# A gather ring of four sequences in place of two in an embedding, attention and mixture-of-experts kernel

**Profiler page.** The page is one execution under the profiler, slowest core; times in us unless marked ns, Lnnn a source line. Parts: engine busy times, 40 slices in busy tenths (PEclk is TensorE's granted clock), DMA queues, the critical chain, the costliest instruction groups (busy, mean ns, idle before and its releaser), DMA issues.

```text
span 2509.1 us, 42864 instructions
## 1 busy us (share of the span) xinstructions
PE 1468.5 (59%) x11377; PEld 1165.2 (46%) x11377; DVE 1375.7 (55%) x6253; ACT 704.7 (28%) x1474; POOL 1850.6 (74%) x1940
## 2 busy tenths in 40 slices
PE   4554567776666675777677777537566655554000
PEld 3443456555555554555565655436444434443000
DVE  5567666666665566666655666545653333333222
ACT  1111133333233332333333433213332222222000
POOL 6377777777677777777777777777777777777776
PEclk8777778888877877888888888768776776676555
DMA  6963346666537775665677878547788888887222
GB/s 239 381 248 137 97 121 190 176 181 181 152 114 222 229 207 170 194 180 174 189 229 229 248 228 238 164 122 234 210 250 256 249 246 241 239 248 206 69 71 62
DMA packets 570883, 490.53 MB, mean 195 GB/s; under 512 B 59793, under 2 KB 527506, under 8 KB 570642
## 3 DMA queue, kind: packets, MB, share of 16 engines
q1 hardware_dynamic: 509202, 361.85, 47.6%
q0 software_dynamic: 61440, 125.95, 17.6%
HBM read 298.81 MB, written 188.74 MB: 194 GB/s over the span
## 4 chain that ended last, share of the span: by engine, by line
POOL 44%; PE 18%; issue 17%; DVE 16%; DVEq 3%; DMA 1%; ACT 0%; POOLq 0%; SPq 0%
POOL y_got L507 28%; POOL x_dram L496 12%; POOL gath L483 4%; PE ps_b L945 3%; PE ps_u L1042 2%; PE ps_e L1008 2%; DVE xn L701 2%; PE ps_y L1052 1%; PE ps_a L970 1%; PE ps_x L907 1%; DVE stats L679 1%; PE ps_b L955 1%; DVE spent L855 1%; PE ps_a L907 1%; PE ps_b L977 1%
## 5 line engine op out<-in xcount | busy, mean ns | idle before, releaser
L496 POOL DMA_INDIRECT x_dram<-xn,idx x768 | 750.5, 977 | 290.6 <-issue 232.0
L507 POOL DMA_INDIRECT y_got<-y_dram,idx x768 | 728.4, 948 | 234.1 <-issue 233.5
L1042 PE MATMUL ps_u<-x_cols,w_exp 128*64 128x128 f32 x4352 | 388.7, 335 | 160.6 <-DVE hid L876 159.4
L867 DVE SCALAR_TENSOR_TENSOR acc<-y_got,weight,acc 128x128 f32<-128x128 f32 x768 | 270.8, 353 | 346.8 <-DMA y_got<-y_dram,idx 290.9
L483 POOL DMA_INDIRECT gath<-emb,ids x384 | 365.6, 952 | 118.2 <-issue 116.0
L1042 PEld LDWEIGHTS ps_u<-x_cols,w_exp 128*64 128x64 f32 x4352 | 308.1, 170 | 221.5 <-issue 212.6
L907 PE MATMUL ps_x<-ident,x_rows 128*128 128x128 f32 x1088 | 209.9, 326 | 280.3 <-DMA x_rows<-x_dram 279.7
L907 PEld LDWEIGHTS ps_x<-ident,x_rows 128*128 128x128 f32 x1088 | 152.3, 168 | 348.5 <-DMA x_rows<-x_dram 305.3
L541 ACT ACTIVATE x_cols<-ps_x 128x512 f32<-128x512 f32 x272 | 162.1, 596 | 415.6 <-PE ps_x L907 377.7
L876 DVE TENSOR_TENSOR hid<-gated,ps_u 128x256 f32<-128x256 f32 x272 | 113.6, 418 | 300.3 <-ACT gated L545 299.4
L1052 PE MATMUL ps_y<-w_exp,hid 64*128 64x128 f32 x2176 | 242.3, 352 | 0.8 <-ACT y_rows L555 0.8
(11 more groups left out here) (165 smaller groups left out, 2191.5 us busy)
## 6 DMA issues: line engine op xcount, KB each, us to landing
w_exp<-experts SPq DMA_DIRECT2D x1088, 128.0 KB
x_rows<-x_dram SPq DMA_DIRECT2D x272, 256.0 KB
y_dram<-y_rows SPq DMA_DIRECT2D x272, 256.0 KB
x_dram<-y_rows SPq DMA_DIRECT2D x12, 4096.0 KB, 27.6
x_dram<-xn,idx POOLq DMA_INDIRECT x768
y_got<-y_dram,idx POOLq DMA_INDIRECT x768
out<-res SPq DMA_DIRECT2D x32, 256.0 KB, 4.0
acc<-out SPq DMA_DIRECT2D x32, 256.0 KB, 4.6
```

What stands on the lines that cost most here:

```text
L496: pool.indirect_dma_start(x_dram[g % BUFS], bass.IndirectOffsetOnAxis(ap=idx[:, s, c, k:k + 1], axis=0), xn2[:, s % XN_RING, c, :], None). ...
L507: pool.indirect_dma_start(y_got[:, r % YG_RING, k, :], None, y_dram[g % BUFS][0:QUADS[g] * QUAD * P, :], bass.IndirectOffsetOnAxis(ap=idx[ ...
L867: last = dve.scalar_tensor_tensor(out=part, in0=y_got[:, r % YG_RING, k, :], scalar=weight[:, s, c, k:k + 1], in1=part, op0=ALU.mult, op1= ...
L1042: last = pe.matmul(ps_u[above, at], w_exp[:, q % W_RING, j, half * INTER:(half + 1) * INTER], chunk(x_cols[:, q % 2, :], j), start=True, s ...
```

**Starting point.**

| what | before |
|---|---|
| median of three runs | 2513.81 us |
| the profiled execution | 2510.8 us |
| its span | 2509.1 us |
| GpSimd (POOL) busy | 1850.6 us (74%) |
| TensorE (PE) busy | 1468.5 us (59%) |
| VectorE (DVE) busy | 1375.7 us (55%) |
| ScalarE (ACT) busy | 704.7 us (28%) |
| mean DMA rate | 195 GB/s |
| share of the chain that ended last: POOL, PE, issue, DVE | 44%, 18%, 17%, 16% |

**Computes.**

```python
h = einsum('bsk,dk->bsd', concat(ngram_embed(x, emb_2, 2), ngram_embed(x, emb_3, 3), ngram_embed(x, emb_4, 4)), proj_w) + proj_b
n = layernorm(h)
scores = (n @ q_w) @ (n @ k_w).T * decay_weights      # strictly causal
h = h + (scores @ (n @ v_w)) @ o_w.T * out_scale
n = layernorm(h)
top_vals, top_idx = top_k(n @ w_gate.T, 6)            # of 64 experts
comb = softmax(top_vals) placed at top_idx
routed = sum_e comb[e] * ((silu(n @ w1[e].T) * (n @ w3[e].T)) @ w2[e])
shared = (silu(n @ w_sg.T) * (n @ w_su.T)) @ w_sd.T
out = h + routed + shared
```

**Modification.** The buffer of gathered embeddings and its semaphores get four entries in place of two. Before the first round three sequences are gathered (0, 1 and 2), and round t gathers sequence t+3 in place of t+1.

```diff
--- before.py
+++ after.py
@@ -45,6 +45,7 @@
 SLOTS = 8
 XN_RING, RANK_RING, RES_RING, ACC_RING, YG_RING = 4, 2, 2, 4, 8
 X_RING, W_RING, Y_RING = 3, 4, 4
+GATH_RING = 4
 LAYOUTS = 2
 BUFS = 3
 ZERO_BLOCKS, ZERO_COLS = 64, 2 * QUAD * P
@@ -126,7 +127,7 @@
         tmp_i = sb("tmp_i", [P, P + 3], I32)
         dcol = sb("dcol", [P, 3])
 
-        gath = sb("gath", [P, 2, NGRAMS, CHUNKS, P])
+        gath = sb("gath", [P, GATH_RING, NGRAMS, CHUNKS, P])
         emb_t = sb("emb_t", [P, NGRAMS, SEQ_LEN])
         h1 = sb("h1", [P, CHUNKS, P])
         stats = sb("stats", [P, CHUNKS, 6])
@@ -245,7 +246,7 @@
         s_zero = sem("s_zero")
         s_zeroed = [sem(f"s_zeroed{par}") for par in range(BUFS)]
 
-        s_gath = [[sem(f"s_gath{par}{n}") for n in range(NGRAMS)] for par in range(2)]
+        s_gath = [[sem(f"s_gath{par}{n}") for n in range(NGRAMS)] for par in range(GATH_RING)]
         s_emb_ps = sem("s_emb_ps")
         s_emb_act = sem("s_emb_act")
         s_emb_dve = sem("s_emb_dve")
@@ -473,16 +474,16 @@
             pool.tensor_tensor(dcol[:, 2:3], dcol[:, 0:1], dcol[:, 1:2], ALU.pow).then_inc(s_pow, 1)
 
             def embed(s):
-                if s >= 2:
-                    pool.wait_ge(s_emb_ps, NGRAMS * (s - 1))
+                if s >= GATH_RING:
+                    pool.wait_ge(s_emb_ps, NGRAMS * (s - GATH_RING + 1))
                 for n in range(NGRAMS):
                     if s == 0:
                         pool.wait_ge(s_ids, n + 1)
                     for c in range(CHUNKS):
                         at = s * CHUNKS + c
-                        pool.indirect_dma_start(gath[:, s % 2, n, c, :], None, emb[n],
+                        pool.indirect_dma_start(gath[:, s % GATH_RING, n, c, :], None, emb[n],
                                                 bass.IndirectOffsetOnAxis(ap=ids[:, n, at:at + 1], axis=0)
-                                                ).then_inc(s_gath[s % 2][n], 16)
+                                                ).then_inc(s_gath[s % GATH_RING][n], 16)
 
             def send(s):
                 g = GROUP_OF[s]
@@ -520,9 +521,11 @@
             pool.affine_select(out=decay_mask, in_=decay_mask, compare_op=ALU.is_gt, fill=0.0,
                                base=0, pattern=[[-1, P]], channel_multiplier=1).then_inc(s_pow, 1)
 
+            for s in range(1, GATH_RING - 1):
+                embed(s)
             for t in range(ROUNDS):
-                if t + 1 < SEQS:
-                    embed(t + 1)
+                if t + GATH_RING - 1 < SEQS:
+                    embed(t + GATH_RING - 1)
                 for s in dispatch[t]:
                     send(s)
                 for s in combine[t]:
@@ -931,12 +934,12 @@
                     if s:
                         pe.wait_ge(s_h2, s)
                     for n, ps in enumerate((ps_a, ps_b)):
-                        pe.wait_ge(s_gath[s % 2][n], 16 * CHUNKS * (s // 2 + 1))
-                        transposes(ps, [gath[:, s % 2, n, c, :] for c in range(CHUNKS)], s_emb_ps)
+                        pe.wait_ge(s_gath[s % GATH_RING][n], 16 * CHUNKS * (s // GATH_RING + 1))
+                        transposes(ps, [gath[:, s % GATH_RING, n, c, :] for c in range(CHUNKS)], s_emb_ps)
                 if slot == 1:
                     pe.wait_ge(s_emb_act, 2 * s + 1)
-                    pe.wait_ge(s_gath[s % 2][2], 16 * CHUNKS * (s // 2 + 1))
-                    transposes(ps_a, [gath[:, s % 2, 2, c, :] for c in range(CHUNKS)], s_emb_ps)
+                    pe.wait_ge(s_gath[s % GATH_RING][2], 16 * CHUNKS * (s // GATH_RING + 1))
+                    transposes(ps_a, [gath[:, s % GATH_RING, 2, c, :] for c in range(CHUNKS)], s_emb_ps)
                 if slot == 2:
                     pe.wait_ge(s_emb_act, 2 * (s + 1))
                     pe.wait_ge(s_emb_dve, s + 1)
```

**Effect.** Run time went down by 1.2%.

The changed kernel takes 2483.24 us (median of 4 runs, 2482.23 to 2486.3) against 2513.64 us: a ratio of 0.9882 with a 95% interval from 0.9867 to 0.9897, 26 to 33 us less. The profiled execution has a span of 2481.7 us against 2509.1 us, 27.4 us less.

What follows compares the result with a forecast made beforehand. GpSimd's 1920 transfers, about 2425 us of the 2509 us span, were taken as the bound, so only its idle time could shrink. The sum was 2513.8 - 30 + 1 = 2485 us, range 2478 to 2500.

Steps and rivals of the forecast that it cites:

- What bounds the kernel: GpSimd: 1920 indirect transfers at 1.25 to 1.28 us, about 2425 of 2509 us; only its idle time can shrink.
- The gap and its filling: GpSimd's 33.90 us wait before the first send: 24 more gathers fill 30 us, about 4 remain, send stays at 109.3.
- When the gain arrives: Two rounds that used to carry the last two sequences' gathers: each 15 us shorter, the 30 us come back only there.
- The margin at the end: Send of sequence 30, 15 us behind its idx: margin expected to hold roughly, at most some 10 us lost.
- The sum's small term: The + 1 us in 2513.8 - 30 + 1 = 2485 us, given without saying what it stands for.
- The strongest other way: Extra gathers during x_dram clearing hold first send until about 145 us: 36 lost against 30 gained, about 2520; slower 0.05.
- The rival account: Theory B of the experiments: a gather ring of two couples GpSimd and TensorE too tightly; three buffers would give about 2484 us.

**Why the prediction was right.**

The cause, outright: GpSimd issues 1920 indirect transfers one after another at about 1.26 us each (2426 us in all, of 2509.1), and the kernel's time is that sum, some 25 us that hardly change, and whatever GpSimd waits for idx, the row places that VectorE writes and a send of rows needs. The change moved two sequences' gathers (24 transfers, 30 us) from rounds in which GpSimd was never idle into its 33.9 us wait before the first send. That wait fell to 4.09 us, GpSimd's summed wait for idx from 58.6 to 27.3 us, and the span from 2509.1 to 2481.7 us. The prediction gave 2485 us, in a range from 2478 to 2500; measured were 2483.24 us.

- **What bounds the kernel.** The prediction took the count of transfers times their spacing as the bound and let only idle time move. Over the kernels built for this, whose spans reach from 2464.6 to 2510.6 us, the span less GpSimd's wait for idx stays between 2450.5 and 2455.9 us, and less GpSimd's busy time too between 599.0 and 600.4 us. This held although the chain of waits gives GpSimd only 44% of the span before and 35% after. That the chain passes to another engine where several are nearly level is a guess that no run tests.
- **The gap and its filling.** It forecast 30 us filled, 4 us left, and the first send unmoved at 109.3 us. Measured: 4.09 us left, the send at 109.09 us. With one buffer added instead of two the wait fell only to 18.33 us, and the kernel took 2496.34 us.
- **When the gain arrives.** It forecast that the gain appears only in the two rounds that used to gather the last two sequences. The send of sequence 26 still starts 1.9 us later than before, that of 27 starts 13.1 us earlier, that of 28 28.1 us earlier. When the two sequences' head start was given up in rounds 3 and 4 instead (those two gather nothing) the time was 2511.03 us, as two waits of 13.83 and 13.52 us appeared at the next sends: the place that the work comes out of matters as much as the place that it goes to.
- **The margin at the end.** The send of sequence 30 started only 15 us behind its idx and had to move by about 30. The prediction expected idx to come earlier too, as VectorE's late rounds hang on earlier sends and fetches, and at most some 10 us to be lost. No loss came: idx was written 20.7 us earlier (at 1801.61 us) and 9.2 us of margin were left. The reason given is borne out: TensorE's wait for rows that the sends write ended 12.9 us earlier (1662.42 us against 1675.36), as the send of sequence 27 did, and a 10.35 us wait of VectorE for fetched rows at 1760 us before the change has no counterpart after it. That such a margin can bite was seen elsewhere: with that head start given up in rounds 16 and 17, GpSimd ran into waits of 1.40 and 5.46 us at 1186 and 1237 us, where idx comes every 50 us, and the kernel took 2489.51 us, keeping 22 to 23 of the 30 us.
- **The sum's small term.** The prediction put 1 us against the 30 and did not say for what. All waits for idx together fell by 31.3 us, and GpSimd's three kinds of transfers were busy 4.2 us longer in the profile after. With the same 1940 instructions GpSimd's busy time in the eight profiles ranges from 1850.6 to 1856.2 us and follows no feature of the schedules, so as far as was seen this is scatter of single executions; its cause stays open. The timed medians, 30.4 us apart, do not show it.
- **The strongest other way.** It was that the extra gathers, issued while the clearing of x_dram fills the DMA engines, would hold up the first send until about 145 us and bring the kernel to about 2520 us. In the changed kernel the DMA engines were fully busy from 50 to 109 us (share 1.02, 399 GB/s; before 1.02, 403 GB/s), and yet a gather took GpSimd the same 0.94 us (the median of 44 between 50 and 104 us, as of all 384) and the first send was not late:

```profile
50.00:109.00 59.00, 33.85 (x169) 27.70 (x170) 32.16 (x148) 12.04 (x17) 41.59 (x45) 0.75 1.02 399
```

This row is the changed kernel's stretch from 50 to 109 us: busy us and instructions of PE, PEld, DVE, ACT and POOL, TensorE's granted clock as a share of full speed, DMA share, GB/s. GpSimd's part was 19.28 us before. The Trainium skill, Perfetto Trace Analysis, section "DMA Instruction — SWDGE (GPSIMD)", says that the profiler's end of such an instruction is when the last descriptor has been generated, not when the data have moved; these bars of 0.94 us beside saturated DMA engines agree.

The rival account, that a deeper ring helps by itself, was wrong. TensorE's matmuls and weight loads waited 12.9 us for gathers before and after. With gathers three sequences ahead only from round 15 on, and the first gap open, the kernel took 2513.17 us against 2513.0 for the kernel before. The Trainium skill, Perfetto Trace Analysis, section "Optimization Strategy", says that a gap which repeats on the engine that should be saturated can mean too few buffers. The five repeating gaps here, 3.3 to 5.8 us each at 480 to 683 us, were ended by VectorE's idx and not by a buffer coming free. With five buffers, which took 2467.86 us, the three at 480, 531 and 580 us were gone all the same, because 36 gathers more had been issued ahead of the first send and GpSimd came later to the next ones; those at 631 and 682 us stayed.

**What to carry to other kernels.**

When an in-order engine issues nearly all the time, list its waits by size and ask which independent work can be issued before each; the gain is the idle time filled, whatever the ring was meant for. Then look where the moved work comes from: it pays only if the engine does not wait in that round or catch up with its input later, and the gain can show up 1500 us after the gap that was filled. Being late at one wait is free as long as later waits of the same engine are there to absorb it: five buffers made the first send 11 us late and still gained about 43 us.

**What was not expected of the hardware.**

A gather costs GpSimd the same with the DMA engines full or not: in the changed kernel 0.94 us busy in the mean, with 0.30 us of issue, between 50 and 104 us, where the DMA share is 1.02, and 0.96 us between 200 and 400 us, where the share is 0.38. The writes of x_dram and the reads of y_got, with 128 rows each, are within 3% of a gather (980 and 949 ns against 957 in the mean of the changed kernel). All three are the times that the profile shows for GpSimd, not the times until the data have landed.
